# A deeper score ring and later reciprocals in a graph-attention stage ahead of a mixture of experts

**Profile.** The page is one execution under the profiler, slowest core; times in us unless marked ns, Lnnn a source line. Parts: engine busy times, 40 slices in busy tenths (PEclk is TensorE's granted clock), DMA queues, the critical chain, the costliest instruction groups (busy, mean ns, idle before and its releaser), DMA issues.

```text
span 1225.0 us, 26009 instructions
## 1 busy us (share of the span) xinstructions
PE 1166.3 (95%) x7702; PEld 1072.6 (88%) x7703; DVE 807.1 (66%) x1701; ACT 576.0 (47%) x1301; POOL 652.1 (53%) x778
## 2 busy tenths in 40 slices
PE   4898999999999999999999999999999999999994
PEld 2788999898999989999998989899989999999973
DVE  6789799989998796307979364453455555545551
ACT  3565578677756677434333353222333333333431
POOL 4673577557554656344554534454554545555553
PEclk8698999999999996999999999999999999999997
DMA  7211121221221241511211274654565666656643
GB/s 234 76 42 29 36 66 51 70 79 45 77 70 39 70 182 44 215 19 18 27 18 18 47 211 74 153 142 86 142 149 132 165 152 148 152 141 150 150 70 60
DMA packets 50465, 117.87 MB, mean 96 GB/s; under 512 B 10768, under 2 KB 11792, under 8 KB 50384
## 3 DMA queue, kind: packets, MB, share of 16 engines
q0 software_dynamic: 18608, 42.74, 19.7%
q1 hardware_dynamic: 31776, 74.10, 18.2%
HBM read 84.97 MB, written 31.85 MB: 95 GB/s over the span
## 4 chain that ended last, share of the span: by engine, by line
PE 77%; DVE 10%; issue 5%; POOL 3%; ACT 2%; DVEq 1%; DMA 1%; ACTq 0%; SPq 0%; POOLq 0%
PE o_ps L1455 14%; PE o_ps L1624 8%; PE o_ps L1625 7%; PE o_ps L1626 7%; PE tr_ps L1440 7%; PE f_ps L1639 5%; PE f_ps L1641 5%; PE f_ps L1640 5%; DVE attention L1024 2%; PE f_ps L1651 2%; PE tr_ps L1611 2%; PE tr_ps L1624 2%; PE tr_ps L1625 2%; PE tr_ps L1626 2%; ACT split L851 1%
## 5 line engine op out<-in xcount | busy, mean ns | idle before, releaser
L494 POOL TENSOR_SCALAR attention<-attention,mx 128x512 f32<-128x512 f32 x256 | 189.3, 742 | 173.7 <-DVE mx L1024 171.3
L1624 PE MATMUL o_ps<-split,xT_hi 128*128 (+1 forms) x696 | 232.7, 334 | 3.1 <-DVE xT_lo L1339 3.1
L1625 PE MATMUL o_ps<-split,xT_hi 128*128 (+1 forms) x696 | 225.3, 324 | 0.0
L1626 PE MATMUL o_ps<-split,xT_lo 128*128 (+1 forms) x696 | 224.2, 322 | 0.0
L644 POOL DMA_INDIRECT out_rows<-t_sb,sidx x71 | 119.9, 1689 | 171.1 <-DVE t_sb L1353 117.2
L708 ACT ACTIVATE attention<-tr_ps 128x512 f32<-128x512 f32 x256 | 152.4, 600 | 119.2 <-PE tr_ps L1440 117.3
L1013 DVE SCALAR_TENSOR_TENSOR f_ps<-f_ps,scol,t_sb 128x512 f32<-128x512 f32 x256 | 180.8, 752 | 12.9 <-ACT f_ps L701 7.3
L1440 PE MATMUL tr_ps<-ident,attention 128*128 128x128 f32 x1024 | 166.0, 287 | 15.6 <-POOL attention L494 10.2
L1335 DVE TENSOR_TENSOR hid<-sg,o_ps 128x352 f32<-128x352 f32 x71 | 36.9, 519 | 183.5 <-ACT sg L855 181.3
L1440 PEld LDWEIGHTS tr_ps<-ident,attention 128*128 128x128 f32 x1024 | 128.4, 161 | 19.2 <-POOL attention L494 16.0
L1455 PEld LDWEIGHTS o_ps<-feat_even,attention 128*128 128x128 f32 x1024 | 133.5, 200 | 11.4 <-issue 8.9
(11 more groups left out here) (253 smaller groups left out, 2185.6 us busy)
## 6 DMA issues: line engine op xcount, KB each, us to landing
w_stage<-in_experts SPq DMA_DIRECT2D x36, 704.0 KB, 5.6
t_sb<-t_rows SPq DMA_DIRECT2D x64, 256.0 KB, 3.2
w_stage<-in_experts SPq DMA_DIRECT2D x18, 768.0 KB, 6.6
x_sb<-in_x SPq DMA_DIRECT2D x4, 1024.0 KB, 7.8
out_rows<-x_sb SPq DMA_DIRECT2D x4, 1024.0 KB, 5.7
xn_rows<-x_sb SPq DMA_DIRECT2D x4, 1024.0 KB, 4.7
out_rows<-t_sb POOLq DMA_DIRECT2D x16, 256.0 KB, 4.1
out_rows<-t_sb,sidx POOLq DMA_INDIRECT x71, 4.9
```

The lines of the kernel that those rows point to most:

```text
L494: nc.gpsimd.tensor_scalar(ring[:, r % RING, :], ring[:, r % RING, :], -1.0, mx[:, r % RING:r % RING + 1], ALU.mult, ALU.add).then_inc(shif ...
L1624: nc.tensor.matmul(bank, xT_hi[:, i, k, :], hi, start=(k == 0), stop=False)
L1625: nc.tensor.matmul(bank, xT_hi[:, i, k, :], lo, start=False, stop=False)
L1626: last = nc.tensor.matmul(bank, xT_lo[:, i, k, :], hi, start=False, stop=(k == KC - 1))
```

**Old kernel.**

| | before |
|---|---|
| median of 3 runs | 1227.85 us |
| the profiled execution's own time | 1226.73 us |
| its span | 1225.0 us |
| PE busy | 1166.3 us (95%) |
| DVE busy | 807.1 us (66%) |
| ACT busy | 576.0 us (47%) |
| POOL busy | 652.1 us (53%) |
| mean granted clock of TensorE | 0.968 |

**Computes.**

```python
def gat_layer(x, adj, W, a_self, a_neigh, b):          # 8 heads, N = 512, F' = 64
    feat = jnp.einsum('nf,hfo->hno', x, W)
    attn_self = jnp.einsum('hno,ho->hn', feat, a_self)
    attn_neigh = jnp.einsum('hno,ho->hn', feat, a_neigh)
    e = jax.nn.leaky_relu(attn_self[:, :, None] + attn_neigh[:, None, :], 0.2)
    e = e + MASK_VAL * (1.0 - adj)[None, :, :]
    alpha = jax.nn.softmax(e, axis=-1)
    out = jnp.einsum('hnm,hmo->hno', alpha, feat) + b[:, None, :]
    return jax.nn.elu(out.transpose(1, 0, 2).reshape(N, -1))
...
x = x + two gat_layers per graph, 4 graphs, with adj = layernorm(x)
x = x + group-limited top-4 of 16 SwiGLU experts and one shared expert, of layernorm(x)
```

**Change tried.** The score ring gets nine slots in place of five; the four new ones lie in memory that only the routing uses later. The reciprocals stand 10 to 12 tiles behind a head's first tile, by a table for each unit, in place of 8; the ELU steps and residual additions follow by the same table. On ScalarE the values and the ELU exponentials stand one tile later. The row statistics of graphs 1 to 3, and their square root and reciprocal, are done together in tiles 8 to 24 (before: graph 1 there, graphs 2 and 3 in the second unit with Newton steps on DVE). The Newton rounds of the second normalization stand in one step in place of four. Eight small reductions of the weight products become two, and the masks of graphs 1 and 2 are made at other tiles.

```diff
-    RING = 5
+    RING = 9
...
-        ring = shared_space(RING * N).rearrange("p (s n) -> p s n", n=N)
+        ring_near = shared_space(5 * N).rearrange("p (s n) -> p s n", n=N)
...
+        with nc.sbuf_tensor("ring_far", [P, RING - 5, N], f32) as ring_far:
+            pass
+        ring = [ring_near[:, s, :] for s in range(5)] + [ring_far[:, s, :] for s in range(RING - 5)]
...
-        TERMS_AT, TURN_AT, TURNED_AT, TURNED_LOW = 12, 13, (1, 3, 5, 7), 6
+        TERMS_AT, TURN_AT, TURNED_AT = 12, 13, (1, 3, 5, 7)
+        TURNED_LOW = [6] * (NU - 1) + [7]
+        LEAD = (10, 10, 10, 11, 11, 12, 12, 12)
+        LAGS = ((10,) * H, LEAD, LEAD[::-1], LEAD, LEAD[::-1], LEAD, (12,) * H, LEAD[::-1])
+        TURN_LAG = [n for unit in LAGS for n in unit]
+        TURN_STEP = {NC * q + n: q for q, n in enumerate(TURN_LAG)}
+        ELU_STEP = {8 * p + TURN_LAG[2 * p + 1] + 8: p for p in range(TILES // 8 - 1)}
...
-                for g, a in ((1, 22), (2, 2 * R), (3, 3 * R + 8)):
+                for g, a in ((1, 25), (2, R + 8), (3, 3 * R + 8)):
...
-                if r % 8 == 3 and 0 <= (r - 19) // 8 < TILES // 8:
-                    add_residual((r - 19) // 8)
+                if r - 1 in ELU_STEP:
+                    add_residual(ELU_STEP[r - 1])
...
-                if r % NC == 3 and 0 <= (r - 7) // NC < TILES // NC:
-                    value_step((r - 7) // NC)
-                if r % 8 == 4 and 0 <= (r - 12) // 8 < TILES // 8:
-                    elu_exp_step((r - 12) // 8)
+                if r % NC == 0 and 0 <= (r - 8) // NC < TILES // NC:
+                    value_step((r - 8) // NC)
+                if r % 8 == 5 and 0 <= (r - 13) // 8 < TILES // 8:
+                    elu_exp_step((r - 13) // 8)
...
-                if r == 11:
+                if r == 22:
                     act.wait_ge(var_done, 2)
-                    nc.scalar.activation(rstd[:, NC:2 * NC], rstd[:, NC:2 * NC], ACT.Sqrt).then_inc(std_done, 1)
+                    nc.scalar.activation(rstd[:, NC:TT], rstd[:, NC:TT], ACT.Sqrt).then_inc(std_done, 1)
...
                 if n == NC:
-                    newton_first(NC * g, NC * (g + 1))
-                if NC < n <= NC + 3:
-                    newton_round(NC * g, NC * (g + 1))
+                    normal_deviation(g)
...
-                if r % NC == 0 and 0 <= (r - 8) // NC < TILES // NC:
-                    reciprocal_step((r - 8) // NC)
-                if r % 8 == 2 and 0 <= (r - 18) // 8 < TILES // 8 - 1:
-                    elu_step((r - 18) // 8)
-                if 8 <= r < 8 + NC:
+                if r in TURN_STEP:
+                    reciprocal_step(TURN_STEP[r])
+                if r in ELU_STEP:
+                    elu_step(ELU_STEP[r])
+                if 8 <= r < 8 + TT - NC:
                     last = statistics(r - 4)
-                if r == 12:
+                if r == 20:
                     then(last)
-                    deviation(NC, 2 * NC)
-                if R + 2 <= r < R + 2 + 2 * NC:
-                    last = statistics(r - R - 2 + 2 * NC)
-                    if r == R + 1 + 2 * NC:
-                        then(last)
-                if 0 <= r - R - 12 < 8 and r % 2 == 0:
-                    later_deviation((r - R - 12) // 2)
-                if 16 <= r < 16 + 2 * KC:
-                    sum_product(r - 16)
+                    deviation(NC, TT)
+                if r in (21, 23):
+                    sum_products((r - 21) // 2)
...
-                if r == 20:
-                    inverse_deviation(NC, 2 * NC, 2).then_inc(inverse_ready, 1)
+                if r == 24:
+                    inverse_deviation(NC, TT, 2).then_inc(inverse_ready, 1)
```

More of the change, by code:

```diff
@@ L493, in from_max @@
                 pool.wait_ge(e_ready, r + 1)
-                nc.gpsimd.tensor_scalar(ring[:, r % RING, :], ring[:, r % RING, :], -1.0, mx[:, r % RING:r % RING + 1],
+                nc.gpsimd.tensor_scalar(ring[r % RING], ring[r % RING], -1.0, mx[:, r % RING:r % RING + 1],
                                         ALU.mult, ALU.add).then_inc(shifted, 1)
@@ L546, in make_mask @@
                 if i == 0 and g == 2:
-                    pool.wait_ge(wa1_ready, 2 * KC)
-                    pool.wait_ge(inverse_ready, 2)
+                    pool.wait_ge(wa1_ready, 2)
                 if i == 0 and g == 3:
@@ L590, in _ @@
                     shared_x_low(r - TILES, r - TILES)
+            add_residual(TILES // 8 - 1)
             def shared_gate(s):
@@ L1024, in score_step @@
                 nc.vector.tensor_tensor_reduce(
-                    out=ring[:, slot, :], in0=z_ps[:, r % 2, :], in1=masks[UNITS[u][0]][:, c, :],
+                    out=ring[slot], in0=z_ps[:, r % 2, :], in1=masks[UNITS[u][0]][:, c, :],
                     scale=1.0, scalar=3.0e38, op0=ALU.add, op1=ALU.min,
@@ L1047, in elu_step, with sum_products @@
                 nc.vector.scalar_tensor_tensor(out_, below_zero, -1.0, values[p % 2], ALU.add, ALU.max).then_inc(elu_done, 1)
[L1049 to L1053, removed]
+            def sum_products(n):
+                if n == 0:
+                    dve.wait_ge(products_ready, 2 * KC)
+                nc.vector.tensor_reduce(out=wa[:, 1:1 + KC, n * H:(n + 1) * H], in_=w1_products[:, n, :, :].rearrange("p k (h o) -> p k h o", h=H),
                                         op=ALU.add, axis=AX.X, negate=True).then_inc(wa1_ready, 1)
@@ L1071, in normal_statistics, with normal_deviation @@
                     then(last)
-            def newton_first(a, b):
+            def normal_deviation(g):
+                a, b = NC * g, NC * (g + 1)
                 for t in range(a, b):
@@ L1081, in newton_first @@
                 then(nc.vector.tensor_scalar(y.bitcast(i32), bits, -1.0, float(0x5f3759df), ALU.mult, ALU.add))
[L1083 to L1099, removed]
+                for _ in range(3):
+                    w = newton[:, 1, a:b]
+                    then(nc.vector.scalar_tensor_tensor(w, y, -0.5, y, ALU.mult, ALU.mult))
+                    then(nc.vector.tensor_tensor(w, w, v, ALU.mult))
+                    then(nc.vector.scalar_tensor_tensor(y, w, 1.5, y, ALU.add, ALU.mult))
             def normalize(g, c):
@@ L1133, in _ @@
                     score_step(r)
-                if r % NC == 0 and 0 <= (r - 8) // NC < TILES // NC:
-                    reciprocal_step((r - 8) // NC)
-                if r % 8 == 2 and 0 <= (r - 18) // 8 < TILES // 8 - 1:
-                    elu_step((r - 18) // 8)
-                if 8 <= r < 8 + NC:
+                if r in TURN_STEP:
[3 more added lines that the diff above has]
+                if 8 <= r < 8 + TT - NC:
                     last = statistics(r - 4)
-                if r == 12:
+                if r == 20:
                     then(last)
-                    deviation(NC, 2 * NC)
-                if R + 2 <= r < R + 2 + 2 * NC:
-                    last = statistics(r - R - 2 + 2 * NC)
-                    if r == R + 1 + 2 * NC:
-                        then(last)
-                if 0 <= r - R - 12 < 8 and r % 2 == 0:
-                    later_deviation((r - R - 12) // 2)
-                if 16 <= r < 16 + 2 * KC:
-                    sum_product(r - 16)
+                    deviation(NC, TT)
+                if r in (21, 23):
+                    sum_products((r - 21) // 2)
                 if r == 25:
-                    dve.wait_ge(wa1_ready, 2 * KC)
+                    dve.wait_ge(wa1_ready, 2)
                     then(nc.vector.tensor_copy(wa_hi[:], wa[:, 1:1 + KC, :]))
                     nc.vector.tensor_tensor(wa_lo[:], wa[:, 1:1 + KC, :], wa_hi[:].bitcast(f32), ALU.subtract).then_inc(wa1_split, 1)
-                u, at = r // R + 1, r % R - TURNED_LOW
+                u, at = r // R + 1, r % R - TURNED_LOW[min(r // R + 1, NU - 1)]
                 if u < NU and UNITS[u][1] == 1 and at in TURNED_AT:
                     turned_low(u, TURNED_AT.index(at))
-                if r == 20:
-                    inverse_deviation(NC, 2 * NC, 2).then_inc(inverse_ready, 1)
+                if r == 24:
+                    inverse_deviation(NC, TT, 2).then_inc(inverse_ready, 1)
                 for g in EARLY:
@@ L1192, in _ @@
                 normal_statistics(LAST, c)
-            newton_first(LAST * NC, TT)
-            for _ in range(3):
-                newton_round(LAST * NC, TT)
+            normal_deviation(LAST)
             for c in range(NC):
@@ L1439, in transpose_step @@
                 for m in range(NC):
-                    last = nc.tensor.transpose(tr_ps[:, r % 2, m, :], ring[:, r % RING, m * P:(m + 1) * P], ident[:])
+                    last = nc.tensor.transpose(tr_ps[:, r % 2, m, :], ring[r % RING][:, m * P:(m + 1) * P], ident[:])
                 last.then_inc(T_done, 1)
```

**Forecast.** In attention neither DVE nor TensorE was taken as the limit throughout; DVE's thin lead made waits. From 1228 us, 12 for waits and 3 for clock came off and 4 for packing went on: 1217 us, range 1203 to 1234.

**Outcome.** About level: a run takes 0.33% more time than it did.

The changed kernel takes 1230.14 us (median of 20 runs, 1225.61 to 1236.08), the one before 1226.13 us on the same footing (1220.94 to 1230.73). The ratio is 1.0033, with a 95% interval of 1.0018 to 1.0048: a change of a third of a per cent, on the slow side. The profiled execution took 1233.02 us.

A forecast was written before the change was run, and what follows sets the result against it.

The forecast's parts named there:

- waits before reciprocals: Attention stage: of DVE's 35.7 us standing before reciprocals, a third comes off the end, 12 us.
- clock: Newton chain near 451 us: DVE's lead carries TensorE over it; up to 12 us back, a quarter counted, 3 us.
- packing: Steps 8 to 24: packed statistics and deviations of twelve tiles, plus a later mask of the second graph, cost 4 us.
- DVE leading by six to eight tiles: Attention stage: the change lets DVE lead by six to eight tiles, some 3 tiles or 4 us more.
- The way in which it could end slower: Where DVE limits, later reciprocals hold ACT and TensorE, which loses its clock, some 12 us each time: 1241 us, chance 0.15.
- putting the rounds in one step: Newton chain near 451 us: packing the rounds into one step was why only a quarter of 12 us, 3 us, was counted.

**Why the prediction was wrong.**

I had forecast 1217 us, a gain of 11 us mainly from a deeper lead of DVE, and the kernel took 1230 instead of 1226 us. **The main cause is the table that places the reciprocals 10 to 12 tiles behind, which costs 16.4 us: with a lag of 10 for all heads, and nothing else altered but the steps that follow the lag, the changed kernel takes 1213.73 instead of 1230.14 us. It eats up a gain of about 12 us that the packed small steps bring.** The two nearly cancel, which is why so large an edit moved the time by 0.3%. My sum was 1228 - 12 (waits before reciprocals) - 3 (clock) + 4 (packing): the 12 came out as nothing, the 4 as a gain of 12 with the Newton rounds in it, and the table's cost of 16 stood in the sum at nothing.

- **I had DVE leading by six to eight tiles.** This step failed. I took the ring and the reciprocal's place for the only bounds of the lead. A third stood untouched in the source: each head's slope row, which ScalarE writes after the exponential of the tile five before the head, into the one bank that it has. With the reciprocals moved away, DVE stopped there: 49.4 instead of 7.3 us of waits. The mean lead rose from 2.9 to only 3.4 tiles. Cutting the ring from nine slots to five left the time where it was (1230.64 us), and a mean lead of 4.1 tiles, reached with the slope row one tile earlier, was no faster than one of 2.9 with lags of 8 (1213.18 and 1213.15 us).

- **A third of DVE's 35.7 us of waits before reciprocals was to come off the end, 12 us.** This is the step that the forecast rests on, and it failed: it is worth nothing. With the lags put back to 8 the wait was there again (34.6 us) and the kernel took 1213.15 us; with a lag of 10 everywhere it was 2.9 us and the time 1213.73 us. DVE stood there only while TensorE was at work, and TensorE paid nothing for it.

- **The way in which it could end slower** was named rightly, late reciprocals holding the in-order ScalarE and through its values TensorE, and I gave it a chance of 0.15 at 1241 us. It is what happened: ScalarE waited 37.8 us for reciprocals, where before it waited for none, and TensorE's weight loads of the mixes waited 9.4 us for the values. What I missed is that with the slope row it closes into a circle. Reciprocals twelve tiles behind stand on DVE behind the first slopes of a later head, which need a slope row that ScalarE writes just before it waits for those reciprocals. All 26 waits of ScalarE were at the 26 heads with a lag of 12. In the third unit a round took 5.83 us a head where TensorE needs 5.12; in units where TensorE itself needs more than that for a head, the same waits cost nothing. Moving the slope row by a single tile opened the circle and gave 17 us. Part of the loss needs no fall of the clock: in the third and fifth units it was 1.00 throughout, and each still lost 3 us. The other 10 us or so lie mostly in the last two units, where the granted clock was lower as well (0.66 against 1.00 from 380 to 400 us, with the table and with a lag of 10), which the prediction had named too.

- **The lead was to carry TensorE over the chain of Newton steps near 451 us, 3 us.** The lead didn't: the granted clock from 445 to 480 us stayed low (0.71 against 0.66), while with lags of 8 and no added lead it was 0.80. But putting the rounds in one step, which I had counted as a drawback, helped by itself, if little: the kernel before with that alone took 1222.98 against 1226.46 us, ratio 0.9977 (0.9957 to 0.9997), its last unit 54.4 instead of 59.2 us, at a clock of 0.85 from 445 to 480 us. One reason is seen in the kernel before (timeline, start, length, what): the spread rounds meet GpSimd at work between them,

```profile
456.14 0.69 POOL L494 TENSOR_SCALAR attention<-attention,mx 128x512 f32<-128x512 f32 x1 [0.92 <-DVE mx L1024]
456.22 0.63 DVE L1087 TENSOR_TENSOR newton<-newton 128x4 f32<-128x4 f32 x1
456.80 1.00 POOL L560 TENSOR_TENSOR split<-w_stage,split 128x384 fp32r<-128x384 f32 x1
456.88 0.94 DVE L1088 SCALAR_TENSOR_TENSOR rstd<-newton,rstd 128x4 f32<-128x4 f32 x1
```

  and in one step they don't, since GpSimd has run out of scores to subtract from (the kernel before with the rounds in one step):

```profile
452.68 0.16 DVE L1086 SCALAR_TENSOR_TENSOR newton<-rstd 128x4 f32<-128x4 f32 x1
452.88 0.16 DVE L1087 TENSOR_TENSOR newton<-newton 128x4 f32<-128x4 f32 x1
453.07 0.16 DVE L1088 SCALAR_TENSOR_TENSOR rstd<-newton,rstd 128x4 f32<-128x4 f32 x1
```

  The same operation of four columns (L1088) took 0.94 us and 0.16 us. All three rounds together lose about 1.9 us of DVE time in this way, an estimate from their rows, so it is not the whole of the last unit's 4.8 us; how the rest and the higher clock come about was not tested. The Trainium skill, GPSIMD Engine Reference, section Specifications, states that GpSimd shares its SBUF interfaces with VectorE and contends with DVE instructions that read two SBUF inputs or run in a two-port mode; these rows agree, L1088 reading two tensors.

- **Statistics and deviations packed into tiles 8 to 24 were to cost 4 us.** The sign was wrong. With only the packing left of the change, the Newton rounds included, the kernel took 1214.10 against 1226.46 us, ratio 0.9897. The second unit fell from 65.0 to 58.7 us. In the kernel before, eight row statistics of 0.69 us each, 5.5 us, stood in that unit's first ten tiles, ahead of the low parts of the turned input that TensorE waits for. TensorE waited up to 3.56 us for one of these, and during that wait the granted clock fell to half, for 10.2 us:

```profile
98.14 0.70 DVE L975 BATCH_NORM_STATS2 stats<-x_sb 128x6 f32<-128x512 f32 x1
...
99.34 0.69 DVE L975 BATCH_NORM_STATS2 stats<-x_sb 128x6 f32<-128x512 f32 x1
...
99.95 0.68 DVE L1063 TENSOR_TENSOR split<-f_ps,split 128x512 fp32r<-128x512 f32 x1
...
100.78 1.09 PE L1472 MATMUL f_ps<-ident,attention 128*128 128x128 f32 x4 [3.56 <-DVE split L1063]
```

  That the statistics are what shortened this unit is read from these rows; no run moved them alone. I had looked only at where the work went to and not at where it was taken from. The first unit, which it went to, did not get longer (91.0 against 92.4 us).

The evidence was in my hands: the wait before reciprocals had TensorE as its releaser, and in the trace of the kernel before TensorE was busy for the whole of these waits (39.0 of 39.0 us, from 30 to 490 us). A wait for the limiting engine is not time to be won. Busy shares of the whole kernel could not tell a good version from a bad one: PE had 95% before, with the table and with a lag of 10, its weight loads 88, 87 and 87%. In one stretch both could. From 157 to 204 us, in the third unit, PE was busy for 46.90 us of 47 before, 45.31 with the table and 47.00 with a lag of 10, and the weight loads for 43.64, 41.88 and 43.86 us. The Trainium skill, Perfetto Trace Analysis, section Identifying the Most-Contended Engine, warns that matmul busy time is a poor measure and names the busy share of the weight loads; in this stretch the two moved alike.

**What to carry to other kernels.**

Before a buffer is deepened, list every wait that ties the producer to its consumers, with the number of tiles that each allows; the shortest is the real depth, and a wait that is taken away is replaced by the next. In a pipeline of engines with fixed program order, moving a step later on one engine and leaving its partner early on another can close a circle whose round is longer than the limiting engine's: add up the round and compare it (here 5.83 with 5.12 us); it costs where the limiting engine has less work for a round than that. And test the parts of such an edit alone, since a gain of 12 and a loss of 16 look like no change together.

**What the runs showed of the hardware.**

In the kernel before, DVE's small operations of the Newton chains (128x4 and 128x8 elements) took 0.16 to 0.17 us with GpSimd idle, and up to 1.20 us beside a GpSimd tensor operation. An operation that reads a single tensor suffers too, the integer shift of 128x4 elements, which took 0.17 us near 230 and 337 us and 1.20 us here:

```profile
450.96 1.27 POOL L560 TENSOR_TENSOR split<-w_stage,split 128x512 fp32r<-128x512 f32 x1
451.05 1.20 DVE L1080 TENSOR_SCALAR newton<-newton 128x4 int32<-128x4 int32 x1
```

It ended as GpSimd's did (451.05 + 1.20 = 452.25 and 450.96 + 1.27 = 452.23 us). That is the pattern: of the 20 such operations that began inside a GpSimd tensor operation, 19 ended 0.01 to 0.03 us after it, whatever was left of it; one was not held (0.16 us). In these chains short operations that ran back to back in a gap of GpSimd's were cheaper than the same ones spread between tiles.
